# Load order, opening order and query order in a four-layer attention and feed-forward kernel

## What was changed

Four things are moved; no arithmetic is added or taken away.

- SyncE's queue in the first attention: the last `load_work` goes behind the first three feed-forward loads.
- The opening of the first attention: the transposes of x blocks 4 to 7 come together, ahead of the first plain query, and so do their copies on VectorE; the sum T2 and its split go behind the drain of the second plain query, into the first period.
- VectorE's wait for the grown x (`h_added`) goes from the end of the first period to the place ahead of the first addition to x.
- The second attention: scores of units 0 and 1 follow the first half's queries; the four queries of the second half stand among units 1 to 4, with their own two banks, and their splits on ScalarE and VectorE go into the loop of units. `xt` is held as two halves. VectorE waits for the complete `kd` ahead of its first shift.

```diff
 # SyncE, first attention
-                    if not first:
+                    if not first and not last:
                         load_work(p)
...
                 ffn.load(sp, 1)
                 sp.wait_ge(v_ready, N)
                 ffn.load(sp, 2)
+                load_work(N - 1)
                 ffn.sync(sp)
 # TensorE, opening
                 value_bank(5, 4, 1, 3)
-                transpose_x(4)
-                transpose_x(5)
+                for b in range(BH, B):
+                    transpose_x(b)
                 pe.wait_ge(q0_loaded, 16)
-                pe.wait_ge(core.xt_copied, BH)
                 plain_query(6, 4, 2, 0, 0)
-                transpose_x(6)
-                transpose_x(7)
                 pe.wait_ge(core.xt_copied, B)
                 plain_query(7, 4, 3, 0, 1)
 # ScalarE, opening
                 high_sum(T1, 1)
-                high_sum(T2, 2)
...
                     if first:
+                        high_sum(T2, 2)
                         high_sum(T3, 3)
 # VectorE, opening
                 drain(5, 1, v[:, 6:8, :])
-                copy_x(4)
-                copy_x(5)
+                for b in range(BH, B):
+                    copy_x(b)
                 drain(6, 2, q00)
-                copy_x(6)
-                copy_x(7)
...
-                dve.wait_ge(xs_sum, 1)
-                dve.tensor_tensor(total(T2), b22, total(T1), ALU.subtract).then_inc(xs_sum, 1)
                 drain(7, 3, q01)
...
                         low_sum(T1, 1)
-                        low_sum(T2, 2)
+                        dve.wait_ge(xs_sum, 1)
+                        dve.tensor_tensor(total(T2), b22, total(T1), ALU.subtract).then_inc(xs_sum, 1)
                         drain(8, 0, q10)
...
                         drain(9, 2, q11)
+                        low_sum(T2, 2)
...
+                        dve.wait_ge(h_added, B)
                         for m in range(4):
                             add_out(at(p, "out"), 2 * m, OUT_BANKS[2 * m % 4])
...
                     step_odd(p, first)
-                    if first:
-                        dve.wait_ge(h_added, B)
 # second attention
-        q_bank = lambda half, g: bank[xt_bank(half * BH + g)]
+        q_bank = lambda half, g: bank[BH + g if half == 0 else 6 + g % 2]
 # TensorE
-                for half in range(2):
-                    pe.wait_ge(core.xt_copied, B * n_norm + (half + 1) * BH)
-                    for g in range(G):
...
-                pe.wait_ge(q_done, 2 * G)
-                pe.wait_ge(kd_done, 4)
+                pe.wait_ge(core.xt_copied, B * n_norm + BH)
+                for g in range(G):
+                    query(0, g)
+                pe.wait_ge(core.xt_copied, B * n_norm + B)
+                pe.wait_ge(kd_done, 2)
+                pe.wait_ge(q_done, 2)
                 scores(0)
                 scores(1)
...
+                    mm.then_inc(v_full, 1)
+                pe.wait_ge(q_done, G - 1)
+                query(1, 0)
                 for u in range(2, UNITS):
...
+                    if u == 2:
+                        pe.wait_ge(q_done, G)
+                        pe.wait_ge(v_done, 2)
+                    if u == 6:
+                        pe.wait_ge(q_done, 2 * G)
+                        pe.wait_ge(kd_done, 4)
+                        pe.wait_ge(w_ready, 2)
                     scores(u)
...
                     transpose_probs(u - 2)
+                    if u < G + 1:
+                        pe.wait_ge(q_done, G + u - 2)
+                        query(1, u - 1)
 # ScalarE
                     if u >= 1:
                         copy_probs(u - 1)
+                    if u < G:
+                        query_high(1, u)
 # VectorE
                 dve.wait_ge(filled, 1)
-                widen_values(0)
-                widen_values(1)
+                dve.wait_ge(kd_done, 4)
                 for u in range(UNITS):
                     shift(u)
+                    if u == 0:
+                        widen_values(0)
+                        widen_values(1)
+                    if u < G:
+                        query_low(1, u)
```

More of the change, by code:

```diff
@@ L1340, in l1_layer @@
         with ExitStack() as early:
-            xt, kt = core.pair(early, "l1x_xt", [P, DC, T]), core.pair(early, "l1x_kt", [P, T])
+            xt = [core.pair(early, f"l1x_xt{half}", [P, DC, HALF]) for half in range(2)]
+            kt = core.pair(early, "l1x_kt", [P, T])
             vt = core.sb(early, "l1x_vt", [P, T])
@@ L1361, in l1_layer @@
         xt_bank = lambda b: (b + BH) % B
-        q_bank = lambda half, g: bank[xt_bank(half * BH + g)]
+        q_bank = lambda half, g: bank[BH + g if half == 0 else 6 + g % 2]
+        in_half = lambda b: slice(b % BH * P, (b % BH + 1) * P)
         half_of = lambda half: slice(half * HALF, (half + 1) * HALF)
@@ L1448, in _, with query @@
                 transpose_x(BH + 3)
-                pe.wait_ge(w_ready, 1)
-                for half in range(2):
-                    pe.wait_ge(core.xt_copied, B * n_norm + (half + 1) * BH)
-                    for g in range(G):
[L1453 to L1463, removed]
+                def query(half, g):
+                    for c in range(DC):
+                        mm = product(pe, q_bank(half, g)[:, :], [w_q[s][:, c, g * P:(g + 1) * P] for s in range(2)],
+                                     [xt[half][s][:, c, :] for s in range(2)], c == 0, c == DC - 1)
+                    mm.then_inc(q_full, 1)
                 def scores(u):
@@ L1516, in project_out @@
                         mm.then_inc(o_full, 1)
-                pe.wait_ge(q_done, 2 * G)
-                pe.wait_ge(kd_done, 4)
+                pe.wait_ge(w_ready, 1)
+                pe.wait_ge(core.xt_copied, B * n_norm + BH)
[4 more added lines that the diff above has]
+                pe.wait_ge(q_done, 2)
                 scores(0)
                 scores(1)
-                pe.wait_ge(v_done, 2)
-                pe.wait_ge(w_ready, 2)
+                for half in range(2):
+                    for y in range(BH):
+                        b = half * BH + y
+                        mm = pe.transpose(bank[4 + half][:, y * P:(y + 1) * P], vt[:, b * P:(b + 1) * P], core.ident[:, :])
+                    mm.then_inc(v_full, 1)
+                pe.wait_ge(q_done, G - 1)
+                query(1, 0)
                 for u in range(2, UNITS):
@@ L1576, in x_high @@
                     act.wait_ge(core.xt_full, B * n_norm + b + 1)
-                    act.activation(xt[0][:, :, b * P:(b + 1) * P],
+                    act.activation(xt[b // BH][0][:, :, in_half(b)],
                                    bank[xt_bank(b)][:, :].rearrange("p (c t) -> p c t", c=DC), ACT.Copy).then_inc(xt_hi, 1)
@@ L1586, in _, with query_high @@
                     x_high(b)
[L1587 to L1594, removed]
+                def query_high(half, g):
+                    act.wait_ge(q_full, half * G + g + 1)
+                    act.activation(q[0][:, g, half_of(half)], q_bank(half, g)[:, :], ACT.Copy, scale=SCALE
+                                   ).then_inc(q_hi, 1)
+                for g in range(G):
+                    query_high(0, g)
+                act.wait_ge(raw_loaded, 32)
+                act.activation(w_o[0][:, :, :], raw[:, :, :], ACT.Copy).then_inc(w_hi, 1)
                 def copy_probs(u):
@@ L1654, in _, with query_low @@
                     dve.wait_ge(xt_hi, b + 1)
-                    dve.tensor_tensor(xt[1][:, :, b * P:(b + 1) * P],
+                    dve.tensor_tensor(xt[b // BH][1][:, :, in_half(b)],
                                       bank[xt_bank(b)][:, :].rearrange("p (c t) -> p c t", c=DC),
[L1657 to L1663, removed]
+                                      as_f32(xt[b // BH][0][:, :, in_half(b)]), ALU.subtract).then_inc(core.xt_copied, 1)
+                def query_low(half, g):
+                    dve.wait_ge(q_hi, half * G + g + 1)
+                    dve.scalar_tensor_tensor(q[1][:, g, half_of(half)], q_bank(half, g)[:, :], SCALE,
+                                             as_f32(q[0][:, g, half_of(half)]), ALU.mult, ALU.subtract
+                                             ).then_inc(q_done, 1)
+                for g in range(G):
+                    query_low(0, g)
                 def widen_values(half):
```

## The computation

```python
x = x + _L0_xattn_ref(_layernorm(x), ctx, mask, position_bias, ln_weight, w_q, w_k, w_v, w_out)
x = x + _L0_ffn_ref(_layernorm(x), W_org, lora_down, lora_up, lora_keys, Wq)
x = x + _L1_xattn_ref(_layernorm(x), ctx, ctx, Wq, Wk, Wv, Wo)
...
def _L1_xattn_ref(queries, keys, values, Wq, Wk, Wv, Wo):
    q = (queries @ Wq).reshape(b, s, KV_HEADS, GROUP, HEAD_DIM)
    k = (keys @ Wk).reshape(b, s, KV_HEADS, HEAD_DIM)
    v = (values @ Wv).reshape(b, s, KV_HEADS, HEAD_DIM)
    scores = jnp.einsum('bqhgd,bkhd->bhgqk', q, k) * scale
    attn = jax.nn.softmax(scores, axis=-1)
    out = jnp.einsum('bhgqk,bkhd->bqhgd', attn, v).reshape(b, s, EMBED)
    return out @ Wo
```

## Baseline

| what | value |
|---|---|
| median of 3 runs | 1869.63 us (1868.19 to 1872.62) |
| the profiled execution's own time | 1867.98 us |
| its span in the profile | 1866.0 us |
| TensorE matmul (PE) busy | 1785.1 us, 96% |
| VectorE (DVE) busy | 1413.0 us, 76% |
| ScalarE (ACT) busy | 650.9 us, 35% |
| GpSimd (POOL) busy | 672.5 us, 36% |
| mean granted clock of TensorE | 0.99 of full speed |

### Profiler output for the unedited kernel

The page is one execution under the profiler, slowest core; times in us unless marked ns, Lnnn a source line. Parts: engine busy times, 40 slices in busy tenths (PEclk is TensorE's granted clock), DMA queues, the critical chain, the costliest instruction groups (busy, mean ns, idle before and its releaser), DMA issues. The chain is left out here.

```text
span 1866.0 us, 29554 instructions
## 1 busy us (share of the span) xinstructions
PE 1785.1 (96%) x10312; PEld 1504.8 (81%) x10312; DVE 1413.0 (76%) x2854; ACT 650.9 (35%) x1783; POOL 672.5 (36%) x453
## 2 busy tenths in 40 slices
PE   7999999999999999996998998879999999999998
PEld 5788899889888889985876665665888888888886
DVE  7677777777777777765546877779788888888886
ACT  4422232233332123214025665531343433343333
POOL 5533433344443343314241003425443343333331
PEclk9999999999999999998999998989999999999999
DMA  4111111011111111101010002010111111011011
GB/s 172 61 51 51 36 36 48 32 51 51 51 51 51 51 39 32 34 12 65 23 45 20 1 26 64 28 62 1 46 35 35 34 34 34 34 34 34 34 35 46
DMA packets 32026, 78.27 MB, mean 42 GB/s; under 512 B 4096, under 2 KB 10944, under 8 KB 31584
## 3 DMA queue, kind: packets, MB, share of 16 engines
q1 hardware_dynamic: 31968, 77.50, 12.6%
HBM read 75.39 MB, written 2.10 MB: 42 GB/s over the span
## 5 line engine op out<-in xcount | busy, mean ns | idle before, releaser
L657 POOL TENSOR_TENSOR l0x_comb<-l0x_neg,l0x_bias 128x1024 f32<-128x1024 bf16 x32 | 69.2, 2161 | 377.2 <-DVE l0x_probs L1058 362.8
L952 ACT ACTIVATE l0x_probs_t<-bank 128x512 f32<-128x512 f32 x32 | 19.1, 596 | 503.0 <-PE bank L794 503.0
L2891 POOL TENSOR_TENSOR l3x_q<-l3x_q,l3x_cross 128x512 f32<-128x512 f32 x64 | 89.8, 1408 | 187.9 <-DVE l3x_q L1862 187.9
L39 PE MATMUL bank<-l0x_w_v_hi,ctx_lo 128*128 128x256 f32 x512 | 144.9, 283 | 0.0
L37 PE MATMUL bank<-l0x_w_v_hi,ctx_hi 128*128 128x256 f32 x512 | 144.9, 283 | 0.0
L38 PE MATMUL bank<-l0x_w_v_lo,ctx_hi 128*128 128x256 f32 x512 | 144.9, 283 | 0.0
L936 ACT ACTIVATE l0x_probs<-l0x_probs,l0x_top 128x129 f32<-128x129 f32 x256 | 99.4, 390 | 53.9 <-DVE l0x_top L1062 53.9
L3078 ACT ACTIVATE l3x_probs<-l3x_probs,l3x_top 128x128 f32<-128x128 f32 x256 | 99.1, 388 | 38.2 <-DVE l3x_top L3159 38.1
L37 PE MATMUL bank<-ctx_hi,l0x_w_k_hi 128*128 128x512 f32 x256 | 103.7, 405 | 7.8 <-DVE ctx_lo L1140 7.8
L1102 DVE TENSOR_TENSOR x<-x,bank 128x512 f32<-128x512 f32 x120 | 82.1, 684 | 37.5 <-PE bank L39 37.5
L37 PE MATMUL bank<-l3x_qin_hi,l3x_w_q_hi 128*128 128x512 f32 x256 | 105.1, 411 | 2.2 <-ACT l3x_v L3112 1.9
(11 more groups left out here) (488 smaller groups left out, 5328.2 us busy)
## 6 DMA issues: line engine op xcount, KB each, us to landing
l0x_raw_k<-L_k_dram SPq DMA_DIRECT2D x32, 256.0 KB, 3.3
l0x_raw_v<-L_v_dram SPq DMA_DIRECT2D x16, 512.0 KB, 3.3
l0x_raw_q<-L_q_dram SPq DMA_DIRECT2D x16, 512.0 KB, 4.3
l0x_raw_o<-L_o_dram SPq DMA_DIRECT2D x16, 512.0 KB, 3.3
l3x_raw<-L_q_dram SPq DMA_DIRECT2D x16, 512.0 KB, 3.2
l3x_raw<-L_o_dram SPq DMA_DIRECT2D x16, 512.0 KB, 3.2
kv_raw<-L_kv_dram SPq DMA_DIRECT2D x8, 512.0 KB, 3.3
l0x_ctx_raw<-ctx_t_dram SPq DMA_DIRECT2D x4, 512.0 KB, 5.7
```

The costliest lines, as they stand in the source:

```text
L39: return pe.matmul(out, lhs[1], rhs[0], start=False, stop=stop)
L657: pool.tensor_tensor(comb[:, :, :], neg[:, :, :], bias[:, j:j + 1, :].to_broadcast([P, B, P]), ALU.add).then_inc(comb_ready, 1)
L952: act.activation(probs_t[:, 0:BH, :], bank[6][:, :].rearrange("p (b n) -> p b n", b=BH), ACT.Copy).then_inc(t_act, 1)
L2891: pool.tensor_tensor(dst[:, part], dst[:, part], cross[n][:, :], ALU.add).then_inc(rotated, 1)
```

## Forecast, written ahead of the run

TensorE bounds the kernel, busy 1785.1 of 1866.0 us, so only part of 80.9 us idle can be won: 7.5 + 1 + 3.5 + 4 = 16 us, 1869.6 - 16 = 1853.6. Predicted 1854 us, range 1847 to 1861.

## Measured

Faster: a run takes 0.62% less time than it did.

| what | before | after |
|---|---|---|
| median | 1869.55 us (4 runs) | 1858.12 us (4 runs, 1857.75 to 1859.49) |
| ratio, with its 95% interval | | 0.9938 (0.9926 to 0.9950) |
| profiled execution's own time | 1867.98 us | 1858.16 us |
| its span | 1866.0 us | 1856.2 us |
| TensorE busy | 1785.1 us | 1786.5 us |

The account below looks back on a forecast made before the run.

Parts of the forecast that it names:

- The load order, forecast at 8.5 us: End of first attention: earlier loads let ScalarE split sooner, winning 7.5 of an 8.9 us wait, plus 1 us of clock.
- The waits named: Opening: TensorE waits of 2.0 us (last split block), 1.5 us (drain) and 1.9 us (grown x), 5.4 us together.
- VectorE's half of the copy: End of first attention: still comes after VectorE's mask and ranking steps, so only 7.5 of 8.9 us were counted.
- a clock that no longer falls: End of first attention: TensorE's clock would no longer fall after the gap, worth 1 us.
- The opening with the wait for the grown x, forecast at 3.5 us: Opening of first attention: regrouped transposes, earlier drain and moved wait win 3.5 of 5.4 us of TensorE waits.
- a sum moved into the first period: First attention: the sum reappears inside the first period, so 3.5 of the 5.4 us were counted.
- The second attention, forecast to win 4 us: Ramp after its queries, TensorE idle 5.7 us: units start about 11 us earlier, second-half queries fill it; 4 us.
- The forecast's way to a slower kernel: 1874 us, chance 0.04: gains at first attention's end and opening vanish; interleaved queries make TensorE hold transposes back 4 us.

## Afterwards

### Why the prediction was right in the total and wrong in a part

The forecast was 1854 us, 16 us less than before; 1858.12 us came, 11.4 us less. The frame held: TensorE bounds the kernel, the matmuls stay, and idle time is what can be won. Its idle time fell by 11.2 us. The main cause of the gain is three of the four moves, the load order and the opening with its wait for the grown x: putting the load order back alone took the kernel from a ratio of 0.9938 to 0.9969 (5.8 us), and putting the opening and that wait back took it to 0.9977 (7.3 us). Together these are 13.1 us, each good to about 3; the new order of the second attention brought none of it. That the total came near had luck in it: the opening gave 3.8 us more than forecast, and the second attention 5.1 less.

- *The load order, forecast at 8.5 us, measured 5.8.* The mechanism was right: the wait for ScalarE's copy went from 8.9 to 0.2 us, and with the old load order it came back at 8.7. The size was off in two terms. The forecast left 1.4 us for VectorE's half of the copy, and TensorE waited 2.8 us for it. The 1.4 us more come from one step of VectorE ahead of that copy, the end of a ranking: it took 1.75 us in place of 0.29, beside a split on GpSimd that the early loads had moved there from 850 to 833 us. And the forecast took 1 us for a clock that no longer falls; it still fell to 0.50, now during the first output products (0.43 us from one to the next in place of 0.23).
- *The opening with the wait for the grown x, forecast at 3.5 us, measured 7.3.* The waits named were the right ones: of their 5.4 us 4.4 went, and with them 0.9 us that the forecast did not name, while 0.3 came new. The forecast took off 1.9 us because a sum moved into the first period, but nothing on TensorE waited for it: the waits of the first 150 us fell from 14.9 to 9.8 us and the last period came 5.0 us earlier. With the opening and the wait put back alone the last period came 5.3 us later, and 1.3 us more were lost at the end of the first attention, to a longer stretch at half clock. The rest of the 7.3 is within the 3 us that such a difference is good to. How much of it is the moved wait and how much the moved transposes no run separates.
- *The second attention, forecast to win 4 us: this step failed.* The step was that the new order starts units about 11 us earlier and fills the ramp, in which VectorE has the first units alone, with the queries of the second half. The units did start earlier (the first scores 20.0 us after the first transposes of x in place of 32.3) and the queries stood in the ramp, and the stage still grew from 52.3 to 56.0 us. With this part alone on the kernel before, the ratio was 1.0004 (0.9992 to 1.0015), and with this part alone put back it was 0.9932 (0.9915 to 0.9948) against 0.9938 (0.9926 to 0.9950). The forecast counted TensorE's idle time and the work to fill it, and did not follow the queries' drains through the streams of the two engines that make them. The high part stands on ScalarE behind a unit's exponential, and the low part on VectorE ahead of the next unit's shift. That closes a ring: shift, exponential, copy, high part, low part, one after the other, 5.68 us for a unit, while TensorE's own work for it takes 4.67. At its end TensorE waited 2.6 us for a shift, and its clock fell to 0.50: of the 3.7 us that the stage grew, 0.9 are idle time and 2.8 are longer products.

The Trainium skill, page "TensorE: Matmul & The Clock Gate", section "Architectural detail: the array is 16× 32×32, not 1× 128×128", states that the queues of ScalarE and VectorE are strictly first in, first out. The traces agree: the scores of the unit that is shifted at 989.03 us had started at 981.51, and VectorE stood idle for 2.52 us in front of the low part that came first in its stream.

That the ring is the cause is shown by opening it: with the low part taken one unit later on VectorE, and nothing else moved, a unit took 4.67 us, the stage 47.3 us (47.1 in a second trace), and TensorE's clock stayed at 1.00 in it. The stage was then 5.0 us shorter than before the change, so in the stage the gain of 4 us that the forecast named was there to be had. In the kernel's time it shows only in part: the kernel so changed took 1850.4 to 1853.1 us in four executions and 1857.1 to 1857.5 in the other four, which is no less than the 1856.7 us with the old second attention. Both traces are of the short executions; what the long ones lose, and where, is open.

The forecast's way to a slower kernel had the interleaved queries hold back the transposes on TensorE for 4 us. The size was nearly that (3.7 us), but TensorE was the engine that waited.

With the 1.1 us that the second attention costs by its ratio (0.9938 - 0.9932 = 0.0006 of 1870), the parts add to 5.8 + 7.3 - 1.1 = 12.0 us; measured were 0.0062 x 1870 = 11.6. Since each part is good to 3 us or more, that they add up so closely is no proof.

### What to carry to other kernels

When work is moved into the idle time of one engine, follow its drains through the streams of the others: an item that waits for a neighbour, placed ahead of the next item that this neighbour waits for, makes two engines take turns. Placing the drain one step later opened the ring (5.68 to 4.67 us for a unit). A load at the head of an in-order queue that waits for a late event holds up every load behind it, and the engines that show it may be two steps away, as here TensorE by way of ScalarE. And work that comes earlier on one engine brings work forward on others: look at what it will then lie beside.

### What the runs showed of the hardware that was not expected

- The times of one kernel fall on more than one level with the granted clock. The kernel before ranged from 1867.39 us at a mean clock of 0.989 to 1873.03 at 0.985 in 13 runs, and the kernel with the ring opened stood at 1850.4 to 1853.1 us (0.991 and 0.992) or at 1857.1 to 1857.5 (0.987). Differences of 2 us between single traces can be the clock's alone.
- Where TensorE drops to half clock differs between traces although the gap ahead is alike: behind a gap of 2.36 us in the second feed-forward block it ran at 0.50 and 0.67 before (1170 to 1174), and behind one of 2.33 us at the same place it stayed at 1.00 after (1160 to 1164). The Trainium skill, page "TensorE: Matmul & The Clock Gate", section "What's actually happening", states that the chip's watch on TensorE's activity is not reset when a kernel starts, so that the moment of the change varies from run to run. That the two traces differ behind like gaps would fit it; no run here shows the watch itself.
- A step of VectorE that takes 0.29 us (the end of a ranking, 128 x 256 float32 to uint8) took 1.75 us where it lay beside a split of 2.35 us on GpSimd, in all five traces in which the two met; it took 0.29 us in the three in which they did not.
